# Third layer's attention: VectorE makes logits two units ahead of the weighing, in place of one

### Which function is being tuned?

```python
def _gat_head(h, node_adj, edge_adj, W, a):
    hW = h @ W
    hp = (node_adj > 0).astype(hW.dtype) @ hW
    hm = (node_adj < 0).astype(hW.dtype) @ hW
    e_plus = jax.nn.leaky_relu(jnp.concatenate([hp, hm], axis=1) @ a, ALPHA)[:, 0]
    e_minus = jax.nn.leaky_relu(jnp.concatenate([hm, hp], axis=1) @ a, ALPHA)[:, 0]
    att = jnp.where(edge_adj > 0, e_plus[None, :], NEG_INF)
    att = jnp.where(edge_adj < 0, e_minus[None, :], att)
    att = jax.nn.softmax(att, axis=1)
    return att * edge_adj @ hW
...
for i in range(1, HEADS):
    edge_support = edge_support + _gat_head(h, node_adj_norm, edge_adj_norm, gat_W[i], gat_a[i])
edge_support = edge_support / HEADS
```

### What does the change do?

VectorE makes the logits of units 0 and 1 first, and then in each turn those of unit g+2 before it weighs unit g. No other engine's program changes, and no buffer does.

```diff
                 logits(0)
+                logits(1)
                 for g in range(GROUPS * NB):
                     h, half, jb = of(g)
-                    if g + 1 < GROUPS * NB:
-                        logits(g + 1)
+                    if g + 2 < GROUPS * NB:
+                        logits(g + 2)
                     weighed(g)
```

### What does the profiler show before the change?

One profiled execution on the slowest core, in us unless ns is written; L12 is line 12 of the kernel. 1 busy time (PEld: TensorE's weight loads), 2 busy tenths in 40 slices (PEclk: granted clock), 3 DMA queues, 4 the chain that ended last, 5 costly groups with the idle time before them and its releaser, 6 DMA issues. The chain is left out here.

```text
span 1839.3 us, 19896 instructions
## 1 busy us (share of the span) xinstructions
PE 1503.7 (82%) x6700; PEld 609.1 (33%) x6700; DVE 1436.8 (78%) x1659; ACT 1219.5 (66%) x1424; POOL 212.8 (12%) x112
## 2 busy tenths in 40 slices
PE   6998877786687887588888888884996779999996
PEld 4664423332232222322222222232542233433333
DVE  5325469999839999799999999967676878788874
ACT  6665666764459999299999999983117934444432
POOL 0000058777300000000000000002002100000000
PEclk9999989999979999699999999995998989999998
DMA  9104522222222221244544555431446445565541
GB/s 345 48 1 188 203 65 68 66 70 70 80 86 77 92 92 46 95 149 172 172 157 161 172 170 169 148 116 49 184 161 225 163 126 172 160 173 171 169 129 46
DMA packets 84668, 239.24 MB, mean 130 GB/s; under 512 B 10627, under 2 KB 16910, under 8 KB 80718
## 3 DMA queue, kind: packets, MB, share of 16 engines
q1 hardware_dynamic: 84566, 237.96, 38.7%
HBM read 201.03 MB, written 36.90 MB: 129 GB/s over the span
## 5 line engine op out<-in xcount | busy, mean ns | idle before, releaser
L2412 ACT ACTIVATE l_U<-l_ps,l_e 128x1024 f32<-128x1024 f32 x96 | 106.8, 1112 | 141.2 <-PE l_ps L2315 141.2
L2326 PE MATMUL l_acc<-l_W,l_hW 128*128 128x512 f32 x384 | 187.4, 611 | 12.1 <-DVE l_W L2461 5.7
L1519 ACT ACTIVATE l_ps<-l_X,l_ad,l_per_head 128x1024 f32<-128x1024 f32 x160 | 192.4, 1203 | 4.9 <-DVE l_X L1555 4.9
L1308 ACT ACTIVATE l_t<-l_masked,l_ad 128x1024 bf16<-128x1024 f32 x180 | 180.9, 1257 | 0.0
L1530 ACT ACTIVATE l_E<-l_ps 128x1024 f32<-128x1024 f32 x160 | 163.2, 1020 | 14.5 <-PE l_ps L1474 13.3
L979 DVE TENSOR_TENSOR_SCAN l_hs<-l_dA,l_state,l_dBu 128x512 f32<-128x512 f32 x128 | 156.8, 1266 | 16.3 <-POOL l_dBu L719 7.4
L2461 DVE TENSOR_TENSOR l_W<-l_U,adjT 128x1024 f32<-128x1024 f32 x96 | 117.4, 1223 | 52.9 <-ACT l_U L2412 52.5
L719 POOL TENSOR_TENSOR l_dBu<-adjT,l_bc 128x1024 f32<-128x1024 f32 x64 | 150.3, 2354 | 54.6 <-DVE l_hs L979 39.8
L1485 PE MATMUL l_acc<-l_E,l_V 128*32 128x512 f32 x1024 | 136.4, 604 | 23.1 <-DVE l_sums L1569 9.9
L1474 PE MATMUL l_ps<-l_BT,ident_b 128*128 128x512 bf16 x512 | 153.7, 382 | 0.0
L1471 PE MATMUL l_ps<-l_rows,ident_b 128*128 128x512 bf16 x320 | 97.8, 387 | 48.1 <-ACT l_ps L1519 37.0
(11 more groups left out here) (375 smaller groups left out, 2654.9 us busy)
## 6 DMA issues: line engine op xcount, KB each, us to landing
l_BT<-adj_masks SPq DMA_DIRECT2D x128, 512.0 KB, 3.3
l_mk<-l_masks SPq DMA_DIRECT2D x96, 512.0 KB, 3.6
adjT<-in_adjT SPq DMA_DIRECT2D x16, 1024.0 KB, 5.6
l_bc<-l_b_rows SPq DMA_DIRECT2D x64, 256.0 KB, 3.1
l_masks<-l_mk SPq DMA_DIRECT2D x32, 512.0 KB, 3.7
adj_bf<-l_adj_b SPq DMA_DIRECT2D x32, 256.0 KB, 2.0
adj_masks<-l_mask SPq DMA_DIRECT2D x16, 512.0 KB, 2.9
l_BT<-l_masks SPq DMA_DIRECT2D x16, 512.0 KB, 4.1
```

The costliest lines, as they stand in the source:

```text
L1308: act.activation(out, masked[:, h % 2, half, :, :].rearrange("p q c -> p (q c)"), ACT.Identity, bias=ad[:, jb, h:h + 1]).then_inc(s_t, 1)
L1519: act.activation(ps[:, g % PR, :, :].rearrange("p q c -> p (q c)"), X[:, g % XR, :], ACT.Prelu, bias=ad[:, jb, h:h + 1], scale=of_heads["e ...
L2326: mm = pe.matmul(acc[:, q, :], hW[:, jb, :], W[:, g % 2, ds(q * CH, CH)], start=jb == 0, stop=jb == NB - 1, skip_group_check=True)
```

### How long did it take before?

| | |
|---|---|
| median of the timed runs | 1846.28 us |
| the profiled execution's own time, and its span | 1841.11 us, 1839.3 us |
| busy over the whole span: TensorE, VectorE, ScalarE | 1503.7, 1436.8, 1219.5 us |
| busy from 1497 to 1790 us of the span (293 us): TensorE, VectorE, ScalarE | 282.14, 238.75, 120.42 us |
| granted TensorE clock in six stretches of it | 0.99, then 1.00 in each |

### What happened to the run time?

New time over old: 1.0306, so slower.

The changed kernel takes 1902.07 us (median, 1898.36 to 1902.81) against 1845.48 us in the same series: a ratio of 1.0306, 95% interval 1.0293 to 1.0319. It is 56.6 us slower.

What follows compares the result with a forecast made beforehand. The prediction took a ring through the engines, 5.98 us per pair of units, as the bound; one logits instruction in it adds 1.29 us over 48 pairs, 62 us, less 5 us: 1846 + 57 = 1903 us, range 1888 to 1916.

Steps and rivals of the forecast that it cites:

- the ring binds: Third layer's attention: a chain through TensorE, ScalarE and VectorE, once per pair of units, sets the pace at 5.98 us.
- the logits can't start before the exp ends: Third layer's attention: logits of unit g+2 go into the PSUM half that the exp of unit g has just read.
- earlier logits bring nothing while the mask waits in TensorE's order: Third layer's attention: logits ready earlier help nothing, as the mask waits for TensorE's queue, not for them.
- the inserted term: One logits instruction between exp and weighing in the odd ring: 1.29 us per pair, 48 pairs, 62 us.
- The 5 us that were to come back: Attention stage: gaps on TensorE and VectorE in a longer pair take in turns and head sums, estimated at 5 us.
- The even units' ring: Third layer's attention: the ring without the sums, about 6.3 us with the same insertion, stays below the odd ring.
- The way to the other side: VectorE's exp wait before weighing (51.7 us) is only a late mask; early logits remove it, about 1795 us; faster 0.05.
- Late masks: Third layer's attention: masks must land one unit sooner, but the units this hits have slack; no size or chance given.

### Why was the prediction right, and where its sizes were off?

The main cause, shown by the runs: in the third layer's attention a ring through three engines (the forecast says four, but its steps name three) sets the pace, and the change puts one VectorE instruction into it. The stage works through 96 units (blocks of 128 source by 1024 target nodes) in pairs of an even and an odd one. TensorE multiplies an odd unit by the head's values (its weighing), sums the pair's exps and adds the next odd unit's mask; ScalarE takes that unit's exp; VectorE multiplies it by the adjacency (its weighing); TensorE weighs again. Before, one turn took 5.98 us; after, 7.18 us, since the logits of the unit two later now stand between exp and weighing. 46 turns hold such logits, and one more stands ahead of the first weighing: 47 x 1.20 = 56.4 us, against 56.6 us measured (1902.07 against 1845.48 us).

- **That the ring binds** was forecast, and holds. With the early logits for odd units alone the kernel took 1899.84 us, for even units alone 1860.61 us, against 1844.69 us without either. The loss hangs on which units' ring the instruction stands in.
- **That the logits can't start before the exp ends** holds. They overwrite the PSUM half which that exp reads; in the trace after, the exp of 1.11 us starts at 1635.41 and the logits at 1636.56. The weighing, whose input was ready at that same moment, starts at 1637.77, behind them. The Trainium skill, in "PSUM — Partial Sum Buffer", section "Engine vs sequencer instructions", says that VectorE's queue is strictly first in, first out; the trace agrees, with the 1.21 us from 1636.56 to 1637.77.
- **That earlier logits bring nothing while the mask waits in TensorE's order** holds: in the trace after, an odd unit's logits of 1.29 us start at 1629.38, and its mask still comes at 1634.77, behind the weighing and the sums. With the sums moved ahead of the weighing the change took 1861.10 us; with the mask also two units ahead 1843.99 us, no slower than before. The forecast said only that earlier logits don't help; the runs add that with this TensorE order they leave no loss against the kernel before. Turns without other work on TensorE then take 5.49 us, TensorE's own work end to end. What these TensorE orders would give with VectorE's old order was not measured.
- **The size of the inserted term** was off: 1.29 us, the recorded duration of the logits, was taken, and 1.20 us per pair was measured. The weighing starts 1.21 us after the logits do. 48 pairs were counted where 47 such terms stand. 62 us became 56.4.
- **The 5 us that were to come back** in the gaps of the longer pair did not: from its first logits to its last weighing the stage took 298.1 us and takes 354.4, 56.3 us more, where the ring alone gives 56.4. Nine turns with other work in them grew by 0.89 to 1.20 us and so gave back 1.1 us together, but the first turn grew by 2.13 us, at a mean granted TensorE clock of 0.78 (0.87 before, in the same turn). The errors, 5.6 us too much and 5 us too little, cancel by luck, so 1903 us came close to 1902.07.
- **The even units' ring** was put at about 6.3 us with the logits in it, below 7.27. Measured with the logits there alone, it is 6.51 us in a turn with transposes on TensorE and 6.07 us in one without, both below the odd ring's 7.18.
- **The way to the other side**, that the weighing's wait for the exp was only a late mask and would vanish, with a time of about 1795 us, did not come. VectorE's wait before the weighing did vanish (51.3 us before, 0.0 after), but 101.7 us of waiting for the exp turned up ahead of the logits. It had been the ring's own wait, not one that earlier logits could shorten.
- **Late masks** cost little: VectorE waited 8.4 us for mask transfers in the whole run, 5.9 before.

### What carries over to other kernels?

Before moving an instruction earlier on one engine, follow the dependencies once round, from an instruction to its successor a few units on, through every engine's program order, and ask whether the instruction lands inside that ring. Here look-ahead on VectorE alone cost 56.6 us, and with TensorE's mask as far ahead, and its sums before its weighing, the time was that of before. Ask too whether there is a free buffer to write: with two PSUM halves, logits two units ahead must wait for the very exp that the weighing waits for. The mark of the ring here was a wait that disappeared from one row and returned, larger, in the row of the moved instruction.

### What did the runs show of the hardware beyond what was expected?

Back to back on VectorE, an instruction starts before the record of the one ahead ends: the logits' record runs from 1636.56 for 1.29 us, to 1637.85, and the weighing starts at 1637.77. In this ring the distance from start to start (1.21 us) was the cost, not the duration (1.29 us).
